# Loading the attention weights from ScalarE's queue, halving the query weights, splitting the probability-value product, and a new table of orders, in a one-core attention and MLP layer

## The chip, the cores and the metric

The kernel runs on one core of a Trainium2 chip. The metric is the device time of one execution in microseconds, median of the runs taken. One execution was also profiled: its span reaches from the first instruction of the program to the last.

## The reference

One layer over x of 4 x 1024 tokens of width 512, in float32. Attention has 16 query heads of 32, one shared key head and one value head, a rotary embedding on the first 16 dimensions of query and key, and a causal window of 128. Behind it stand a residual, a layer norm, a gated MLP of inner width 1536 whose weights are rounded to fp8, a second residual and a second layer norm.

```python
q, k, v = x @ Wq, x @ Wk, x @ Wv              # k, v: one head of 32; rope on q and k
scores = q k^T * 32**-0.5 + mask              # 0 <= i - j < 128
x = layernorm(x + softmax(scores) v @ Wo + bo)
gate = silu((x @ fp8(gate_w)) * gate_scale)
up = (x @ fp8(up_w)) * up_scale
x = layernorm(x + ((gate * up) @ fp8(down_w)) * down_scale)
```

## The kernel before

The tokens are cut into 16 groups of 256, each of two tiles of 128. For float32 accuracy most operands are held as a high and a low part (`xt_hi` and `xt_lo`, `wq_hi` and `wq_lo`), and a product is three TensorE passes or two.

The work of a group is cut into named steps, and every engine has its own list of them. On TensorE: XT (transposes x, two halves), Q (query projection, two halves of 24 matmuls), KV (keys and values), KT (transposes keys), S.a.r (scores of tile a, four heads r), PT.a.r (transposes probabilities), PV.a (40 matmuls, probabilities times values), WO.a (output projection), X1T.a, G.i and U.i (gate and up, chunk i of 12) and DN.i (down). On the other engines a step of the same name does what belongs to it:

- ScalarE: S copies the scores of the previous 128 keys to `prob`; E takes the exponentials; PT, XT, QH, KH, KT, O2 and X1T copy a high part out of PSUM; A1 is the tanh of the gate, B the high part of the hidden values.
- VectorE: S merges the scores (`copy_predicated`, signal `s_merged`) and takes the maximum; PT makes the low part of the transposed probabilities, PM the masked copy `ptc` of both parts; Q turns the queries; KV reads keys and values and turns the keys; A1 and A2 finish the hidden values; LN1, LNS, LN2, Y, YA, YS and YN are the layer norms.
- GpSimd: N divides the probabilities by their sums, QA and QH finish the query parts, B is the low part of the hidden values, XB adds the bias to the residual.
- SyncE issues the DMAs: LD loads x and two tables for the rotary embedding (`pos` and `turn`), QP writes the query parts to the scratch `q_bounce` in HBM, and QS reads them back, twice over, into `q_stack` on 128 partitions.

The three sorts of weights are prepared once. SW.n makes the high part on ScalarE and the low part on VectorE of the key (0), value (1), query (2) and output (3) weights. The MLP weights come in 36 chunks of 128x512 (C on SyncE), and each is rounded to fp8 values by WE (near values, VectorE), W (far values, ScalarE), WA (joins them, VectorE) and W on GpSimd.

Nothing is scheduled when the kernel runs: the lists are written out. `FIRST` holds, for each engine, the steps of the weights and of groups 0 to 2 until the pipeline is full; a step `S.0.0:1` is that of group 1. `ORDER` is one round: in round n, from 3 to 18, a step `PV.0:1` is that of group n-1. All rounds are the same list, without the steps of groups that don't exist. Engines meet only by semaphores, and each runs its list strictly in order. The waits that matter below are these, by what the TensorE step waits for:

- PV.a waits for `pt_masked` of all four PM of its tile, since its second half of 20 matmuls reads `ptc`.
- Q.0 waits until the last score of the group before is merged, since both use the PSUM tensor `pair`.
- G.i waits for A2.(i-2) of VectorE, since `gu` has two buffers.
- S.0.0 waits for the key copy (KT of ScalarE) and for the loads of `q_stack`.
- The first Q.0 waits for both halves of `xt_lo` and for the low part of the whole query weights (`w_lo` 3).

Group 0 has a start of its own: SyncE issues `ident`, x, `pos`, `turn`, the masks, the scales, the key, value and query weights, and then the chunks. TensorE begins with a transpose of the scales.

Of the kernel before, what the change touches and what calls it, by code (L numbers as in the profile page):

```python
# [49 lines left out]
WEIGHT_SCALE = (1.0, 1.0, SCALE, 1.0)  # L50
# [1099 lines left out]
```

## Time and profile before

| | |
|---|---|
| time, median of 3 | 1088.1 us (1087.81 to 1092.25) |
| the profiled execution | 1089.82 us, span 1088.0 us, mean granted TensorE clock 0.968 |
| TensorE matmuls busy | 981.7 us (90% of the span) |
| VectorE busy | 867.4 us (80%) |
| ScalarE busy | 599.4 us (55%) |
| GpSimd busy | 502.3 us (46%) |
| DMA | 96.44 MB, 32.8% of the engines' span |

The profiled execution took 1.7 us longer than the median, and 1.8 us of its time lie outside its span. Busy time of TensorE is the union of its matmuls. Because all rounds are the same list, one round shows what most of the span does; the start and the end are to be read by themselves. A clock of 1.00 is 2.4 GHz and 0.50 is 1.2 GHz.

### The profile page before, as it was taken

Reading aid. Unit: us, or ns where it says so; the run is one execution under the profiler, and the core shown is the slowest. Engines: PE = TensorE matmul, PEld = TensorE weight load, DVE = VectorE, ACT = ScalarE, POOL = GpSimd, SP = SyncE. Lnnn points to the kernel's source line nnn. Section 1 sums busy time; section 2 is a strip of 40 time slices with the busy share of each in tenths; the row PEclk is TensorE's granted clock in tenths of the full one; section 3 lists DMA queues with packets and bytes.
Section 4 is the critical chain, followed back from the end, with each engine's and each line's share of the span. In section 5 each row is a group of like instructions: output and inputs, shape, how many; then the busy total and the mean of one; then the engine's idle time right before and its main releaser. Section 6 shows DMA issues by size and latency. Waiting matters only on the chain.

```text
span 1088.0 us, 22385 instructions
## 1 busy us (share of the span) xinstructions
PE 981.7 (90%) x7841; PEld 809.6 (74%) x7841; DVE 867.4 (80%) x1636; ACT 599.4 (55%) x1884; POOL 502.3 (46%) x701
## 2 busy tenths in 40 slices
PE   1456799999999999999999999999999999999896
PEld 0344577878787887878787887878787887878575
DVE  4499698969788896979788897979788897978663
ACT  3255474647464664747464564747364564747331
POOL 0446264454536364454536364454526354454522
PEclk9658899999999999999999999999999999999998
DMA  7754606160513316160513416150512416140100
GB/s 205 170 164 133 165 1 152 40 153 2 157 36 99 93 44 149 40 153 1 148 44 92 100 41 153 40 152 2 142 50 84 110 40 152 38 119 1 40 7 33
DMA packets 82208, 96.44 MB, mean 89 GB/s; under 512 B 11288, under 2 KB 62896, under 8 KB 78000
## 3 DMA queue, kind: packets, MB, share of 16 engines
q1 hardware_dynamic: 82096, 95.02, 32.8%
q8 instruction: 62, 1.02, 0.4%
q14 instruction: 50, 0.41, 0.1%
HBM read 69.82 MB, written 25.17 MB: 87 GB/s over the span
## 4 chain that ended last, share of the span: by engine, by line
PE 44%; DVE 39%; issue 10%; ACT 3%; DMA 1%; POOL 1%; SPq 1%; DVEq 0%; POOLq 0%; ACTq 0%
PE down L704 9%; PE gu L690 7%; PE gu L691 7%; DVE prob L902 6%; DVE ptc L922 5%; PE turned L657 4%; DVE mlp_tmp L970 3%; DVE pt L915 3%; PE turned L635 3%; DVE mlp_tmp L964 3%; PE turned L553 3%; PE turned L554 3%; PE turned L555 3%; PE pair L622 2%; DVE top L905 2%
## 5 line engine op out<-in xcount | busy, mean ns | idle before, releaser
L1086 POOL TENSOR_TENSOR hid_lo<-mlp_tmp,hid_hi 128x256 fp32r<-128x256 f32 x192 | 153.4, 800 | 187.8 <-ACT hid_hi L812 187.4
L779 ACT ACTIVATE prob<-prob,top 128x128 f32<-128x128 f32 x512 | 198.5, 395 | 23.4 <-DVE top L905 23.3
L1077 POOL TENSOR_TENSOR prob<-prob,recip 128x512 f32<-128x512 f32 x128 | 144.0, 1129 | 139.0 <-DVE recip L910 138.6
L690 PE MATMUL gu<-x1t_hi,gate_q 128*128 128x256 f16 x768 | 179.7, 274 | 17.7 <-DVE mlp_tmp L970 17.6
L690 PE MATMUL gu<-x1t_hi,up_q 128*128 128x256 f16 x768 | 179.4, 274 | 0.0
L691 PE MATMUL gu<-x1t_lo,gate_q 128*128 128x256 f16 x768 | 178.8, 273 | 0.0
L691 PE MATMUL gu<-x1t_lo,up_q 128*128 128x256 f16 x768 | 178.8, 273 | 0.0
L786 ACT ACTIVATE pt<-turned 128x512 f16<-128x512 f32 x128 | 75.8, 592 | 160.0 <-PE turned L635 160.0
L704 PE MATMUL down<-down_q,hid_hi 128*128 128x512 f32 x384 | 157.8, 411 | 0.3 <-POOL hid_lo L1086 0.3
L704 PE MATMUL down<-down_q,hid_lo 128*128 128x512 f32 x384 | 150.8, 393 | 0.0
L964 DVE SCALAR_TENSOR_TENSOR mlp_tmp<-mlp_tmp,gu 128x256 f32<-128x256 f32 x192 | 79.4, 414 | 51.1 <-ACT mlp_tmp L806 49.3
L773 ACT ACTIVATE prob<-pair,pos 128x512 f32<-128x512 f32 x128 | 87.6, 684 | 59.0 <-PE pair L622 58.8
L806 ACT ACTIVATE mlp_tmp<-gu,half_g 128x256 f32<-128x256 f32 x192 | 89.7, 467 | 47.1 <-PE gu L691 47.1
L690 PEld LDWEIGHTS gu<-x1t_hi,gate_q 128*128 128x128 bf16 x768 | 75.1, 98 | 48.9 <-DVE mlp_tmp L970 35.6
L902 DVE COPY_PREDICATED prob<-seen_q,pair 128x512 f32<-128x512 uint8 x128 | 92.9, 726 | 21.9 <-ACT prob L773 21.5
L922 DVE TENSOR_TENSOR ptc<-pt,seen_h 128x1024 f16<-128x1024 f16 x128 | 106.6, 862 | 0.6
L622 PE MATMUL pair<-k_stack,q_stack 128*128 128x256 f32 x512 | 92.1, 304 | 14.8 <-DVE prob L902 9.9
L779 ACT ACTIVATION_READ_ACCUMULATOR prob<-prob,top 128x1 f32 x512 | 99.3, 194 | 0.0
L915 DVE SCALAR_TENSOR_TENSOR pt<-turned,pt 128x512 f16<-128x512 f32 x128 | 87.4, 683 | 13.0 <-ACT pt L786 11.4
L812 ACT ACTIVATE hid_hi<-mlp_tmp 128x256 fp32r<-128x256 f32 x192 | 78.9, 412 | 30.8 <-DVE mlp_tmp L970 21.4
L970 DVE SCALAR_TENSOR_TENSOR mlp_tmp<-gu,half_gu,mlp_tmp 128x256 f32<-128x256 f32 x192 | 92.0, 479 | 4.2 <-POOL hid_lo L1086 1.2
L622 PEld LDWEIGHTS pair<-k_stack,q_stack 128*128 128x128 f32 x512 | 75.8, 199 | 24.3 <-DVE prob L902 11.7
(106 smaller groups left out, 2231.8 us busy)
## 6 DMA issues: line engine op xcount, KB each, us to landing
q_stack<-q_bounce SPq DMA_DIRECT2D x128, 256.0 KB, 6.2
q_bounce<-q_parts SPq DMA_DIRECT2D x128, 128.0 KB, 2.0
xin<-in_L_attn_x SPq DMA_DIRECT2D x16, 512.0 KB, 8.9
x<-in_L_attn_x SPq DMA_DIRECT2D x16, 512.0 KB, 3.8
out<-x SPq DMA_DIRECT2D x16, 512.0 KB, 2.8
turn<-const_ident SPq DMA_DIRECT2D x16, 384.0 KB, 10.4
stage<-in_L_ffn_gate_w SPq DMA_DIRECT2D x12, 256.0 KB, 4.9
stage<-in_L_ffn_up_w SPq DMA_DIRECT2D x12, 256.0 KB, 4.6
```

The costliest lines, as they stand in the source:

```text
L622: last = nc.tensor.matmul(pair[:, n // 2, (n % 2) * 2 * P:(n % 2 + 1) * 2 * P], q_stack[:, a, HQ * r + n, :], keys, start=True, stop=True)
L690: nc.tensor.matmul(gu[:, i % 2, u, :], w[:, i, c, :], x1t_hi[:, c, :], start=(c == 0), stop=False)
L691: last = nc.tensor.matmul(gu[:, i % 2, u, :], w[:, i, c, :], x1t_lo[:, c, :], start=False, stop=(c == DC - 1))
L704: last = nc.tensor.matmul(down[:, a, :], part[:, i % HID, a * P:(a + 1) * P], down_q[:, i, :], start=(i == 0 and n == 0), stop=(i == IC - ...
L779: last = nc.scalar.activation(prob_of[a][:, h, :], prob_of[a][:, h, :], ACT.Exp, bias=top[:, h:h + 1], accum_out=total_of[a][:, h:h + 1])
L902: nc.vector.copy_predicated(p4, seen_q[:].unsqueeze(1).broadcast_to([P, HQ, P]), scores[:, :, 1, :]).then_inc(s_merged[0], 1)
L915: nc.vector.scalar_tensor_tensor(out=pt[:, r, 1, :, :].rearrange("p h n -> p (h n)"), in0=bank_c, scalar=P_SCALE, in1=pt[:, r, 0, :, :].re ...
L922: nc.vector.tensor_tensor(ptc[:, r, :, :, :].rearrange("p u h n -> p (u h) n"), pt[:, r, :, :, :].rearrange("p u h n -> p (u h) n"), seen_ ...
L964: nc.vector.scalar_tensor_tensor(out=silu_t[:, i % 2, :], in0=tanh_t[:, i % 2, :], scalar=1.0, in1=gu[:, i % 2, 0, :], op0=ALU.add, op1=AL ...
L970: nc.vector.scalar_tensor_tensor(out=hid_t[:, i % 2, :], in0=gu[:, i % 2, 1, :], scalar=half_gu[:, i:i + 1], in1=silu_t[:, i % 2, :], op0= ...
L1077: nc.gpsimd.tensor_tensor(p4, p4, recip_of[a][:, HQ * r:HQ * r + HQ].unsqueeze(2) .broadcast_to([P, HQ, P]), ALU.mult).then_inc(normalised ...
L1086: nc.gpsimd.tensor_tensor(hid_lo[:, i % HID, :], hid_t[:, i % 2, :], hid_hi[:, i % HID, :].bitcast(F32), ALU.subtract).then_inc(hid_split[ ...
```

## The change

Five things are changed together.

1. The loads of the query, key and value weights are issued by ScalarE, in this order, as its first instructions, and no longer by SyncE. SyncE issues x first and `ident` behind it.
2. x has its own signal (`x_in`, 16), apart from the tables (`t_in`, 32). XT waits for x alone; the VectorE steps that use the tables wait for `t_in`. The query weights are prepared in two halves, SW.2 and SW.3, with a signal for each; the output weights become SW.4. Q.0 waits for the first half and Q.1 for the second.
3. `q_bounce` is laid out by tile first, so that the high and low parts of a tile are 64 rows in a row, and `q_stack` is filled by two loads of 64 partitions for each tile in place of four of 32.
4. PV is cut in two steps of 20 matmuls each. PV multiplies the unmasked probabilities and waits for `pt_split`; PW multiplies the masked ones and waits for `pt_masked`.
5. The lists in `FIRST` and `ORDER` are others. The small VectorE steps of the masks and scales, which stood ahead of the lists, are now the step IN within `FIRST`.

```diff
-WEIGHT_SCALE = (1.0, 1.0, SCALE, 1.0)
+WEIGHT_SCALE = (1.0, 1.0, SCALE, SCALE, 1.0)
...
-        x_in = signal("x_in", 48)
+        x_in, t_in = signal("x_in", 16), signal("t_in", 32)
...
-        stacked = [signal(f"stacked{a}", 64) for a in range(TILES)]
+        stacked = [signal(f"stacked{a}", 32) for a in range(TILES)]
...
+        def query_half(w, c, half):
+
+            return w[:, c, half * 2 * P:(half + 1) * 2 * P].rearrange("p (d h) -> p d h", h=H)
...
                 sp.dma_start(xin[:], x_t[:, ts, :]).then_inc(x_in[0], 16)
-                sp.dma_start(pos[:, off % 2, :, :], rows_t[:, ts, :]).then_inc(x_in[0], 16)
+                if off == 0 and reg is None:
+                    sp.dma_start(ident[:], ident_d[:, 0:P]).then_inc(ident_in[0], 16)
+                sp.dma_start(pos[:, off % 2, :, :], rows_t[:, ts, :]).then_inc(t_in[0], 16)
...
-                    for u in range(4):
-                        sp.dma_start(q_stack[u * HD:(u + 1) * HD, a, :, :].bitcast(F32),
-                                     q_bounce[u % 2, a].rearrange("c e h n -> (c e) h n")).then_inc(stacked[a][0], 16)
+                    for u in range(2):
+                        sp.dma_start(q_stack[u * 2 * HD:(u + 1) * 2 * HD, a, :, :].bitcast(F32),
+                                     q_bounce[a].rearrange("v c e h n -> (v c e) h n")).then_inc(stacked[a][0], 16)
...
                     a, = args
-                    if off == 0 and reg is None and a == 0:
-                        pe.wait_ge(w_lo[0], 3)
+                    if off == 0 and reg is None:
+                        pe.wait_ge(w_lo[0], 3 + a)
...
+                    of = what == "PW"
+                    if of:
+                        wait(pe, pt_masked, g, 4 * a + 4)
+                    else:
+                        wait(pe, pt_split, g, 4 * a + 4)
...
-            step(("SW", 0), (None, 0))
-            step(("SW", 1), (None, 0))
+            for n, (dst, src) in ((2, (wq_stage, wq)), (0, (wk_stage, wk)), (1, (wv_stage, wv))):
+                nc.scalar.dma_start(dst, src.rearrange("(c p) n -> p c n", p=P)).then_inc(w_in[n][0], 16)
             act.wait_ge(zeroed[0], 1)
             run(act, "scalar", step)
```

Of the lists, this is the line of TensorE in `ORDER` that ends a round, before and after:

```diff
-        PT.0.1:1 S.1.2:1 DN.0:2 G.4:2 U.4:2 G.5:2 U.5:2 PT.0.2:1 DN.1:2 S.1.3:1 DN.2:2 KV:0 PT.0.3:1 Q.0:0 Q.1:0 G.6:2
-        U.6:2 PV.0:1 G.7:2 DN.3:2
+        U.4:2 XT.1:0 PT.0.1:1 DN.1:2 DN.2:2 S.1.2:1 G.5:2 U.5:2 KV:0 PT.0.2:1 S.1.3:1 G.6:2 U.6:2 PT.0.3:1 DN.3:2
+        Q.0:0 Q.1:0 PV.0:1 PW.0:1 G.7:2
```

The instructions that this moves are shown at three places. The first is the start of ScalarE's program. `prob` holds the unprepared query weights there and later the output weights, `kv_stage` those of key and value, `stage` a chunk, `turned` the transposed x. Before:

```order
L730 ACT_TABLE_LOAD
L730 ACTIVATE wkv<-kv_stage 128x4x32 x2
L730 ACTIVATE wq_hi<-prob 128x512 x4
L724 ACTIVATE far<-stage 128x512 x4
L737 ACTIVATE xt_hi<-turned 128x512 x2
L724 ACTIVATE far<-stage 128x512 x2
L754 ACTIVATE q_parts<-q_cos 128x512
```

After the change:

```order
L827 DMA prob<-in_L_attn_Wq 128x4x512
L827 DMA kv_stage<-in_L_attn_Wk 128x4x32
L827 DMA kv_stage<-in_L_attn_Wv 128x4x32
L742 ACT_TABLE_LOAD
L742 ACTIVATE wkv<-kv_stage 128x4x32 x2
L749 ACTIVATE xt_hi<-turned 128x512
L742 ACTIVATE wq_hi<-prob 128x256 x4
L736 ACTIVATE far<-stage 128x512 x2
L749 ACTIVATE xt_hi<-turned 128x512
L742 ACTIVATE wq_hi<-prob 128x256 x4
L771 ACTIVATE q_parts<-pair 128x512
L766 ACTIVATE q_parts<-q_cos 128x512
```

Three loads stand ahead of everything; the first copy of x stands ahead of the query weights and no longer behind all of them and four chunks; and the query weights are two blocks with the second copy of x between them.

The second place is the end of a round on VectorE (round 6; all rounds are alike). L915 is PT, L922 a PM, L886 and L888 are Q.0, L863 to L873 KV, L964 and L970 A1.5 and A2.5, for which TensorE's G.7 waits, L893 Q.1 and L929 O3.0. Before:

```order
L915 SCALAR_TENSOR_TENSOR pt<-turned,pt 128x512
L922 TENSOR_TENSOR ptc<-pt,seen_h 128x1024 x2
L886 TENSOR_TENSOR q_cos<-pair,turn 128x512
L888 TENSOR_TENSOR q_sin<-pair,turn 128x512
L922 TENSOR_TENSOR ptc<-pt,seen_h 128x1024 x2
L863 COPY kv_f<-turned 128x128
...
L873 TENSOR_TENSOR k_part<-k_part 128x2x16
L910 RECIPROCAL recip<-total 128x4
L964 SCALAR_TENSOR_TENSOR mlp_tmp<-mlp_tmp,gu 128x256
L970 SCALAR_TENSOR_TENSOR mlp_tmp<-gu,half_gu,mlp_tmp 128x256
L893 TENSOR_TENSOR q_parts<-pair,q_parts 128x512
```

After the change, where the line numbers are 27 higher:

```order
L942 SCALAR_TENSOR_TENSOR pt<-turned,pt 128x512
L949 TENSOR_TENSOR ptc<-pt,seen_h 128x1024 x3
L991 SCALAR_TENSOR_TENSOR mlp_tmp<-mlp_tmp,gu 128x256
L913 TENSOR_TENSOR q_cos<-pair,turn 128x512
L915 TENSOR_TENSOR q_sin<-pair,turn 128x512
L890 COPY kv_f<-turned 128x128
...
L900 TENSOR_TENSOR k_part<-k_part 128x2x16
L997 SCALAR_TENSOR_TENSOR mlp_tmp<-gu,half_gu,mlp_tmp 128x256
L956 SCALAR_TENSOR_TENSOR o_lo<-turned,o_hi 128x512
L920 TENSOR_TENSOR q_parts<-pair,q_parts 128x512
```

All PM of the tile stand ahead of Q.0, one of them already ahead of this piece; A1.5 stands ahead of Q.0; A2.5 is still behind KV.

The third place is TensorE in the same round, around G.7. L690 and L691 are a G or U (in the first rows U.6, in the last G.7), L657 the 40 matmuls of PV. Before:

```order
L690 MATMUL gu<-x1t_hi,up_q 128x256
L691 MATMUL gu<-x1t_lo,up_q 128x256
L657 MATMUL turned<-pt,v_parts 32x512 x20
L657 MATMUL turned<-ptc,vd_parts 32x512 x20
L690 MATMUL gu<-x1t_hi,gate_q 128x256
```

After the change, where L604 to L606 are the end of Q.1, L668 is PV and PW, and L702 is G.7:

```order
L604 MATMUL pair<-xt_hi,wq_hi 128x256
L605 MATMUL pair<-xt_hi,wq_lo 128x256
L606 MATMUL pair<-xt_lo,wq_hi 128x256
L668 MATMUL turned<-pt,v_parts 32x512 x20
L668 MATMUL turned<-ptc,vd_parts 32x512 x20
L702 MATMUL gu<-x1t_hi,gate_q 128x256
```

The 48 matmuls of Q.0 and Q.1 have moved from ahead of G.6 and U.6 to between them and PV, and the two halves of the product now have a wait each.

## Rows read from the trace of the kernel before

**Rows 1.** Busy time, granted clock and DMA by stretches of the span.

```profile
core 0: us, PE busy (x) PEld busy (x) DVE busy (x) ACT busy (x) POOL busy (x), PEclk, DMA share, GB/s
8.00:26.00 18.00, 2.40 (x9) 1.61 (x9) 10.32 (x20) 8.76 (x14) 1.35 (x2) 1.00 0.78 220
50.00:121.00 71.00, 41.60 (x251) 31.47 (x250) 58.57 (x100) 36.26 (x108) 34.68 (x43) 0.69 0.61 164
121.00:161.00 40.00, 37.41 (x297) 30.83 (x298) 37.15 (x70) 29.25 (x98) 18.75 (x19) 0.93 0.16 48
161.00:961.00 800.00, 777.33 (x6372) 646.31 (x6371) 665.49 (x1267) 465.25 (x1500) 385.34 (x539) 1.00 0.32 86
961.00:1088.00 127.00, 112.07 (x852) 88.99 (x850) 83.73 (x162) 52.21 (x154) 49.19 (x73) 0.97 0.15 40
```

**Rows 2.** Timeline of TensorE at round ends: start, duration, instruction, idle before.

```profile
468.43 0.28 PE L690 MATMUL gu<-x1t_hi,gate_q 128*128 128x256 f16 x1 [1.28 <-DVE mlp_tmp L970]
...
518.78 0.36 PE L601 MATMUL pair<-xt_hi,wq_hi 128*128 128x256 f32 x1 [0.30 <-DVE prob L902]
...
526.17 1.26 PE L657 MATMUL turned<-pt,v_parts 128*32 128x512 f16 x20
...
529.80 0.28 PE L690 MATMUL gu<-x1t_hi,gate_q 128*128 128x256 f16 x1 [1.29 <-DVE mlp_tmp L970]
```

**Rows 3.** Waits of TensorE from 200 to 1000: total, times, longest.

```profile
PE gu L690 <- DVE mlp_tmp L970: 16.8, 13, 1.4
```

**Rows 4.** Timeline of VectorE at the same round end.

```profile
519.87 1.28 DVE L922 TENSOR_TENSOR ptc<-pt,seen_h 128x1024 f16<-128x1024 f16 x2
...
523.06 2.37 DVE L922 TENSOR_TENSOR ptc<-pt,seen_h 128x1024 f16<-128x1024 f16 x2
...
526.34 1.04 DVE L870 TENSOR_TENSOR k_part<-kv_f,pos 128x32 f32<-128x32 f32 x1
...
529.26 0.48 DVE L970 SCALAR_TENSOR_TENSOR mlp_tmp<-gu,half_gu,mlp_tmp 128x256 f32<-128x256 f32 x1
```

**Rows 5.** Timeline around PV.1 and the key copy, several engines.

```profile
480.75 0.66 PE L635 MATMUL turned<-ident,prob 128*128 128x128 f32 x4
...
482.07 0.69 DVE L915 SCALAR_TENSOR_TENSOR pt<-turned,pt 128x512 f16<-128x512 f32 x1
...
482.60 0.39 ACT L763 ACTIVATE k_stack<-pair 128x256 fp32r<-128x256 f32 x1
...
482.80 0.92 DVE L922 TENSOR_TENSOR ptc<-pt,seen_h 128x1024 f16<-128x1024 f16 x1
...
486.64 0.60 ACT L792 ACTIVATE o_hi<-turned 128x512 fp32r<-128x512 f32 x1 [1.27 <-PE turned L657]
```

**Rows 6.** Timeline of the start, TensorE and ScalarE.

```profile
8.26 1.11 PE L573 MATMUL turned<-ident,xin 128*128 128x128 f32 x4
...
13.16 3.95 ACT L730 ACTIVATE wq_hi<-prob 128x512 fp32r<-128x512 f32 x4 [2.88 <-DMA prob<-in_L_attn_Wq]
...
19.09 0.57 ACT L737 ACTIVATE xt_hi<-turned 128x512 fp32r<-128x512 f32 x1
...
26.24 0.55 PE L601 MATMUL pair<-xt_hi,wq_hi 128*128 128x256 f32 x1 [3.27 <-DVE xt_lo L854]
```

**Rows 7.** DMA issues of the first 20 us: median us to landing.

```profile
prob<-in_L_attn_Wq SPq DMA_DIRECT2D x1, 1024.0 KB, 7.4
```

**Rows 8.** Timeline of the first scores: SyncE's queue and TensorE.

```profile
41.87 3.62 SPq L489 DMA_DIRECT2D q_stack<-q_bounce  x8
...
49.57 1.20 PE L622 MATMUL pair<-k_stack,q_stack 128*128 128x256 f32 x4 [3.88 <-DMA q_stack<-q_bounce]
```

**Rows 9.** Groups of VectorE from 50 to 121: busy, mean, idle before.

```profile
L841 DVE SCALAR_TENSOR_TENSOR grid<-far,near 128x512 bf16<-128x512 fp8e4 x19 | 15.5, 825 | 1.5 <-POOL up_q L1032 0.9 <-DVE near L832 0.4 <-ACT far L724 0.2
...
L832 DVE TENSOR_SCALAR near<-stage 128x512 fp8e4<-128x512 f32 x19 | 11.0, 601 | 0.0
```

**Rows 10.** Timeline of TensorE in round 16.

```profile
1013.67 1.79 PE L657 MATMUL turned<-pt,v_parts 128*32 128x512 f16 x20 [4.04 <-DVE ptc L922]
```

More of the change, by code:

```diff
@@ L476, in park_q @@
                     for a in range(TILES):
-                        sp.dma_start(q_bounce[v, a, 2 * half:2 * half + 2].rearrange("c e h n -> (e h) c n"),
+                        sp.dma_start(q_bounce[a, v, 2 * half:2 * half + 2].rearrange("c e h n -> (e h) c n"),
                                      q_parts[:, v, 2 * half:2 * half + 2, a * P:(a + 1) * P].bitcast(F32)).then_inc(parked[a][0], 16)
@@ L563, in step @@
                     half, = args
-                    wait(pe, x_in, g, 48)
+                    wait(pe, x_in, g, 16)
                     if half == 0:
@@ L615, in step @@
                         wait(pe, kt_copied, g, 1)
-                        wait(pe, stacked[a], g, 64)
+                        wait(pe, stacked[a], g, 32)
                     if r > 0 or a > 0:
@@ L637, in step @@
                     last.then_inc(pt_full[0], 1)
-                elif what == "PV":
+                elif what in ("PV", "PW"):
                     a, = args
-                    wait(pe, pt_masked, g, 4 * a + 4)
-                    if a == 0:
+                    of = what == "PW"
[3 more added lines that the diff above has]
+                        wait(pe, pt_split, g, 4 * a + 4)
+                    if of:
+                        pass
+                    elif a == 0:
                         wait(pe, vd_split, g, 1)
@@ L651, in step @@
                     prev = (here - 1) % 4
-                    terms = [(of, part, half) for of in range(2) for half in range(2) for part in range(PARTS - half)]
-                    for n, (of, part, half) in enumerate(terms):
+                    terms = [(part, half) for half in range(2) for part in range(PARTS - half)]
+                    for n, (part, half) in enumerate(terms):
                         v = vd_parts[:, here, part, :] if of else v_parts[:, prev, part, :]
@@ L656, in step @@
                             probs = (ptc if of else pt)[:, r, half, :, :].rearrange("p h n -> p (h n)")
-                            last = nc.tensor.matmul(turned[r * HD:(r + 1) * HD, 1, :], v, probs, start=(n == 0),
-                                                    stop=(n == len(terms) - 1), tile_position=(0, r * HD))
-                    last.then_inc(pv_done[0], 1)
+                            last = nc.tensor.matmul(turned[r * HD:(r + 1) * HD, 1, :], v, probs, start=(not of and n == 0),
+                                                    stop=(of and n == len(terms) - 1), tile_position=(0, r * HD))
+                    if of:
+                        last.then_inc(pv_done[0], 1)
                 elif what == "WO":
@@ L857, in step @@
                 elif what == "KV":
-                    wait(dve, x_in, g, 48)
+                    wait(dve, t_in, g, 32)
                     wait(dve, kv_full, g, 1)
@@ L881, in step @@
                     if half == 0:
-                        wait(dve, x_in, g, 48)
+                        wait(dve, t_in, g, 32)
                         wait(dve, q_full, g, 1)
```

162 lines of the change are left out of this document (80 added, 82 removed).

## The prediction

> **What bounds the kernel now.** I read the stretches first [rows 1]. From 161 to 961, thirteen rounds, TensorE is busy 777.33 of 800 us at a granted clock of 1.00, VectorE 665.49, ScalarE 465.25. So TensorE's own work sets the middle, and only its idle 2.8% can be had there. From 50 to 121, before the pipeline is full, TensorE is busy 41.60 of 71 us at a mean clock of 0.69, and VectorE 58.57: that is a chain of waits in which VectorE has the largest share. From 121 to 161 both are nearly full (37.41 and 37.15 of 40). The end, 961 to 1088, has 15 us of idle TensorE.
>
> Then I looked for the idle time of a round. G.7 begins at 468.43 and again at 529.80, so a round takes 61.37 us; ahead of it TensorE stands still for 1.29 us, and ahead of Q.0 for 0.30 us [rows 2]. The wait ahead of G.7 is always for A2 of VectorE, 13 times and 16.8 us in all [rows 3]. A round without both would take 59.8 us.
>
> Between Q.0 at 518.78 and PV at 526.17 stand 64 matmuls of 256 columns [rows 2], which makes 0.115 us each: 0.92 for a G or a U, 0.92 for a DN too (four of 512 columns, two units each), and PV's 40 take 529.80 - 1.29 - 526.17 = 2.34, so 1.17 for a half. I use these below.
>
> **The rounds.** No operation is added or taken away except that PV's halves have a wait each, so the question is what is late in the new order.
>
> At G.7: A2.5 ended at 529.74, and G.7 started 0.06 later [rows 2, 4]. TensorE's way from WO.1 to G.7 gains U.11, which moved behind WO.1, and DN.3, which moved ahead of G.7: 1.84 us more work. VectorE's way from LN1.1 to A2.5 gains A1.11 and A2.11 (0.48 each at most [rows 4]) and loses three reciprocals, which are small; I count 0.5. Net 1.3 us of relief against a wait of 1.29. There may be more: two PM took 1.28 us at 519.87 and 2.37 at 523.06, and the turn of the key 1.04 at 526.34 for 32 columns [rows 4]. In the new order no PM follows Q.0, so that excess of 1.09 us can go, or land on KV. So the wait goes, with 0 to 1.1 us to spare.
>
> Here a rule bears. The Trainium skill, SBUF — State Buffer, "Who interferes with whom", says that a VectorE instruction with two SBUF inputs and a GpSimd instruction that reads SBUF share one read interface, and one blocks until the other ends. By it the 1.09 us were a block by GpSimd's QA, and would pass to KV, whose turn reads SBUF twice: spare 0 and not 1.1, with the same sum.
>
> At Q.0: ahead of it stand, since S.1.3, DN.2, KV and PT before, and G.6, U.6, PT and DN.3 after, about as much. VectorE reaches S.1.3 behind one PM and one PT, no longer behind YN.1, PT, A2 and R. I take 0.2 of the 0.30 as gone.
>
> New waits: PV.1 stood far behind PT.1.3, and now only G.10 and U.10 stand between. PT.1.3 began at 480.75, its low part was there at 482.76, its mask at 483.72 [rows 5]. In the new list PM.1.2 comes in between, 0.64 us (half of the 1.28 [rows 4]). So the masks are ready 3.6 us after PT.1.3 begins. TensorE needs about 0.5 + 0.92 + 0.92 + 1.17 = 3.5 until PW.1, so it waits 0.1. PV.1 itself, at 2.3 with its part due at 2.0, doesn't. Then ScalarE: KT's copy now stands behind O2.1, so S.0.0 gets its keys 0.60 + 0.39 and some 0.1 of hand-over after PW.1 ends [rows 5], 1.1 us, where only G.11 (0.92) stands between: 0.2. I count 0.4 for both with hand-overs.
>
> Gain of a round: 1.29 + 0.2 - 0.4 = 1.1 us, 14 us over 13 rounds. Bounds: nothing (each removed wait comes back elsewhere), and 1.6 a round, 21 us.
>
> The stack loads carry the same bytes in half as many DMAs. In a round they aren't waited for: of TensorE's waits only those of rows 2 count. I put them at nothing. Their cover is the work from Q to S.0.0 of the next round; it shrinks by some 2 us because Q stands later. If the cover were gone, each us would cost 13.
>
> **The start.** TensorE begins to transpose at 8.26, but ScalarE copies the first half of x only at 19.09, because the query weights (landed at 13.16, 3.95 us of work) and four chunks stand ahead; Q.0 starts at 26.24 [rows 6]. In the new order x is copied first. The query weights landed 7.4 us after their issue [rows 7]. Issued at the start they share the engines with x, its tables and the masks, all in all 2.3 MB; at the 220 GB/s of [rows 1] that is 10.5 us, so with 2 us for start and landing they and the key and value weights are there between 9 and 14 us. I take 13.5, late in this range, since the small value weights are last in that queue and stand first in ScalarE's list. From there: XT.0 0.6, half of the weights 2.2, two chunks 1.1, and on VectorE a chunk 0.8, the low half 2.0, XT.1 0.7: 20.9. So Q.0 starts about 5 us earlier (bounds 2 and 9). From Q.0 to the first scores at 49.57 it is 23.3 us, mostly writing and reading q: eight loads are issued from 41.87, and the scores wait for four of them [rows 8]. One more chunk of 256 KB stands ahead of these loads: 0.5 to 1.2 us. **Term: -4.5 us (-1 to -8).**
>
> The Trainium skill speaks against a gain from the other queue: DMA: Bandwidth & Descriptors, "Issuing engines are not separate DMA queues", says that all DMAs end on the same 16 engines, and that a second issuer only saves issue time. By it, x and the weights slow each other, and what is left is the new order of the copies. That agrees with the sum, which rests on the copies and on shared engines.
>
> **The filling of the pipeline.** Between S.0.0 and PM.1.3 of group 0, VectorE has 5 near and 6 joining steps less (17 and 17 before, 12 and 11 after). They take 11.0 / 19 = 0.58 and 15.5 / 19 = 0.82 us [rows 9]: 7.8 us less. VectorE is busy 82% there, and the scores' way through ScalarE is the rest; I take half, 3.9. The steps come back: 2 and 2 (2.8 us) until A2.5 of group 0 and 2 and 3 behind, where both engines are nearly full [rows 1]. I take 2 us as lost. **Term: -2 us (-6 to +2).** The clock there can rise or fall with how full TensorE is (0.69, 0.93 [rows 1]); this is in the bounds.
>
> **The end.** In round 16 there are no XT, KV and Q, and PV.0 waits 4.04 us for the masks [rows 10]. In the new order PV.0 waits for the low part only, DN.3 stands ahead of it, and one PM is done earlier. That hides 1.17 and about 0.6. **Term: -2 us (-4 to 0).**
>
> **The sum.** -14 - 4.5 - 2 - 2 = -22.5 us. The profiled execution took 1089.8 us (span 1088.0), which gives 1067.3; the median of the runs is 1.7 us below it, so 1065.6, or 1066.
>
> **The rivals.**
> - *The rounds stay.* VectorE is busy 83% of a round and its list is strict; if the relief at G.7 is eaten by waits at PV.1, S.0.0 and within the round, only the other 8.5 us remain: 1080. For it speaks that relief and wait are equal (1.3 and 1.29); against it, that a PM less collides.
> - *The start gives nothing.* TensorE's first instruction needs the scales, which stand behind 1.1 MB of SyncE's loads that now share with 1.1 MB more. If this eats the 5 us, it is 1070, and 1072 if the filling gives nothing either.
> - *Neither:* 1086, no change.
> - *Slower, by collisions of VectorE and GpSimd.* A step that took 0.2 more or less by its size took 1.04 [rows 4]. New neighbours can collide more often. With 0.5 us of spare, three more such hits a round (2.7 us) between LN1.1 and A2.5 make TensorE wait 2.2 us: rounds of 62.5, +14 us, and with the other terms 1094. It decides from 2.3 us of new excess a round, where nothing is left of the gain. The page on SBUF of the Trainium skill named above is the rule for this case.
>
> **How the numbers follow.** The forecast, 1058 to 1072, has 0.50. That the start or the filling gives nothing (1070 to 1076) has 0.16, that the rounds stay (1076 to 1082.6) 0.17, better than 1058 0.03: faster by over 0.5% (5.4 us, about what can be told from no change here) 0.86. Neither: 0.08. Slower: 0.06. The range of 8 in 10 leaves out the last two cases and the best one: 1056 to 1083.
>
> **What would show it.** In the changed profile, G.7 should follow PW.0 without an idle time over 0.3 us, rounds should be 60.0 to 60.6 us apart, a small wait should stand ahead of PW.1 or S.0.0, Q.0 should start near 21 and the first scores near 45, and PV.0 of round 16 should wait less than 1 us. I would be wrong if VectorE falls behind within a round, so that S, G or PT wait for it in several places; if q_stack is late for S.0.0; or if the first transposes start after 13 us.

## The result: 1048 us where 1066 was forecast

The changed kernel took 1047.95 us (median of 4 runs, 1047.22 to 1048.61), the kernel before 1090.17 us (4 runs, 1087.81 to 1092.82). The ratio is 0.9612, with a 95% interval of 0.9582 to 0.9641: 3.9% faster, and 8 us below the lower end of the range. The profiled execution has a span of 1046.8 us (before 1088.0) at a mean granted clock of 0.968, as before.

TensorE was busy 974.9 us (93%), VectorE 834.5 us, where it had 867.4. These are the stretches of [rows 1] in the kernel after, with the same columns (here 961 to 1046.8 reaches to the end):

```profile
core 0: us, PE busy (x) PEld busy (x) DVE busy (x) ACT busy (x) POOL busy (x), PEclk, DMA share, GB/s
8.00:26.00 18.00, 8.73 (x44) 7.96 (x45) 9.31 (x19) 8.17 (x15) 0.73 (x1) 1.00 0.87 200
50.00:121.00 71.00, 48.41 (x283) 36.72 (x284) 56.16 (x100) 39.18 (x124) 32.98 (x43) 0.70 0.57 159
121.00:161.00 40.00, 37.12 (x300) 30.04 (x299) 36.88 (x73) 27.43 (x89) 23.29 (x25) 1.00 0.23 66
161.00:961.00 800.00, 799.29 (x6600) 674.30 (x6599) 662.33 (x1311) 479.48 (x1542) 381.07 (x550) 1.00 0.34 88
961.00:1046.80 85.80, 74.80 (x581) 59.27 (x579) 53.47 (x111) 34.79 (x106) 34.88 (x56) 0.97 0.07 25
```

In the 800 us from 161 TensorE stands still for 0.7 us, where it stood still for 22.7. Its waits from 200 to 1000 (total, times, longest) are these, where [rows 3] had 16.8 us:

```profile
PE turned L668 <- DVE ptc L949: 0.5, 1, 0.5
PE turned L668 <- DVE pt L942: 0.5, 1, 0.5
PE turned L556 <- DVE o_lo L956: 0.4, 1, 0.4
```

Each comes once; none belongs to a round. To see where 41.2 us went, I lay the starts of the same TensorE steps side by side (us from the span's start; the number behind the colon is the group):

```
              before    after    gained so far
Q.0:0          26.24    19.68     6.6
S.0.0:0        49.57    45.78     3.8
G.7:0         160.10   152.18     7.9
G.7:1         222.57   214.13     8.4
G.7:13        959.36   924.68    34.7
G.7:14       1017.52   977.07    40.5
DN.11:15     1077.67  1036.48    41.2
```

So start and filling gave 8.4 us (forecast 6.5), the twelve full rounds from G.7:1 to G.7:13 26.2 us, 2.19 each (forecast 1.1), and the end with its thinner round 6.5 us (forecast 2). The thirteenth full round, the first one, is counted with the filling here.

**What a round gained.** TensorE's steps follow each other without a gap, so the time from one step's first matmul to the next step's first is the full price of a step, wait of the next included. Means of 8 rounds, summed by kind of step; the middle columns are two experiments told below:

```
         before   masks first   five moves    after
PV, PW     5.91          4.80         4.55     4.55
PT         3.85          3.84         3.39     3.15
U         10.73         10.69        10.52    10.19
G         10.45         10.45        10.44    10.71
DN        11.81         11.81        12.04    11.88
WO         5.49          5.49         5.49     5.60
others    13.17         13.17        13.26    13.13
round     61.41         60.25        59.69    59.21
```

PV (with PW) fell by 1.36 us: the wait ahead of G.7, shown as 1.29 idle [rows 2]. PT fell by 0.70, of which 0.60 is the wait ahead of Q.0 (0.96 us from PT.0.3 to Q.0 before, 0.36 from PT.0.3 to DN.3 now), shown as 0.30 idle [rows 2]. All else together is -0.24 with the other 0.10 of PT: U and X1T have cheaper neighbours, G, XT and WO dearer ones. This is TensorE of the kernel after in the round that answers to [rows 2]:

```profile
501.01 0.60 PE L638 MATMUL turned<-ident,prob 128*128 128x128 f32 x4
501.37 0.48 PE L716 MATMUL down<-down_q,hid_hi 128*128 128x512 f32 x1
...
502.38 0.28 PE L604 MATMUL pair<-xt_hi,wq_hi 128*128 128x256 f32 x1
```

No idle time stands ahead of either. VectorE in the same place (answers to [rows 4]), and under it GpSimd:

```profile
502.89 1.89 DVE L949 TENSOR_TENSOR ptc<-pt,seen_h 128x1024 f16<-128x1024 f16 x3
504.69 0.41 DVE L991 SCALAR_TENSOR_TENSOR mlp_tmp<-mlp_tmp,gu 128x256 f32<-128x256 f32 x1
...
507.23 0.89 DVE L895 TENSOR_TENSOR k_part<-kv_f,pos 128x64 f32<-128x64 f32 x1
508.04 0.18 DVE L897 TENSOR_TENSOR k_part<-kv_f,pos 128x32 f32<-128x32 f32 x1
508.26 0.19 DVE L900 TENSOR_TENSOR k_part<-k_part 128x32 f32<-128x32 f32 x1
508.37 0.48 DVE L997 SCALAR_TENSOR_TENSOR mlp_tmp<-gu,half_gu,mlp_tmp 128x256 f32<-128x256 f32 x1
```

```profile
506.75 1.29 POOL L1079 TENSOR_TENSOR q_cos<-q_cos,q_sin 128x512 f32<-128x512 f32 x1 [5.49 <-DVE q_sin L915]
508.78 1.28 POOL L1084 TENSOR_TENSOR q_parts<-q_cos,q_parts 128x512 fp32r<-128x512 f32 x1 [0.74 <-ACT q_parts L766]
```

Between 508.04 and 508.78 GpSimd does nothing, and the two small turns of the key take 0.18 and 0.19 us. Three masks take 1.89 us, where before two of them took 2.37 [rows 4]. A2.5 ends at 508.85, 1.36 us ahead of G.7 at 510.21. Over all rounds (VectorE, 200 to 1000: busy, mean ns), before and then after:

```profile
L922 DVE TENSOR_TENSOR ptc<-pt,seen_h 128x1024 f16<-128x1024 f16 x104 | 84.9, 847 | 0.4
L985 DVE TENSOR_TENSOR x<-mlp_tmp,x 128x512 f32<-128x512 f32 x27 | 26.7, 990 | 0.0
L870 DVE TENSOR_TENSOR k_part<-kv_f,pos 128x32 f32<-128x32 f32 x13 | 13.5, 1042 | 0.0
L873 DVE TENSOR_TENSOR k_part<-k_part 128x32 f32<-128x32 f32 x13 | 8.5, 654 | 0.4
L868 DVE TENSOR_TENSOR k_part<-kv_f,pos 128x64 f32<-128x64 f32 x13 | 5.5, 420 | 0.4
L877 DVE TENSOR_TENSOR k_part<-k_part 128x128 f32<-128x128 f32 x13 | 3.4, 259 | 0.0
```

```profile
L949 DVE TENSOR_TENSOR ptc<-pt,seen_h 128x1024 f16<-128x1024 f16 x112 | 77.1, 719 | 0.0
L1012 DVE TENSOR_TENSOR x<-mlp_tmp,x 128x512 f32<-128x512 f32 x26 | 17.8, 684 | 0.0
L897 DVE TENSOR_TENSOR k_part<-kv_f,pos 128x32 f32<-128x32 f32 x13 | 2.3, 179 | 0.0
L900 DVE TENSOR_TENSOR k_part<-k_part 128x32 f32<-128x32 f32 x13 | 2.5, 192 | 0.4
L895 DVE TENSOR_TENSOR k_part<-kv_f,pos 128x64 f32<-128x64 f32 x13 | 11.6, 890 | 0.4
L904 DVE TENSOR_TENSOR k_part<-k_part 128x128 f32<-128x128 f32 x13 | 12.0, 920 | 0.0
```

The first four kinds became shorter on the same shapes, one of them almost six times, and the last two became longer: one of 128x64 in KV, which now runs beside GpSimd's QA, and one of 128x128 in KH. All six take both inputs from SBUF. Summed over all 16 groups the four lost 43 us and the two gained 14. This is most of the 33 us by which VectorE's busy time fell; it has no operation less.

### The profile page after: what moved, and what is told of

Same layout as the page of the kernel before. It is cut to its first block, busy times and chain, and to the rows that moved or that the text cites. A ratio compares the mean times of both kernels' runs of the same rounds, so it can differ in the third digit from the quotient of the medians.

```text
span 1046.8 us, 22331 instructions
## 1 busy us (share of the span) xinstructions
PE 974.9 (93%) x7841; PEld 813.7 (78%) x7841; DVE 834.5 (80%) x1640; ACT 598.3 (57%) x1888; POOL 486.3 (46%) x701
## 4 chain that ended last, share of the span: by engine, by line
PE 88%; DVE 4%; ACT 2%; issue 2%; DMA 1%; SPq 1%; POOL 1%; POOLq 0%; DVEq 0%; ACTq 0%
PE down L716 17%; PE gu L702 16%; PE gu L703 15%; PE turned L668 7%; PE pair L625 6%; PE turned L638 5%; PE pair L604 3%; PE turned L556 3%; PE pair L605 3%; PE pair L606 3%; PE turned L558 3%; PE turned L557 3%; PE turned L588 2%; PE turned L576 1%; PE turned L688 1%
## 5 line engine op out<-in xcount | busy, mean ns | idle before, releaser
L1099 POOL TENSOR_TENSOR hid_lo<-mlp_tmp,hid_hi 128x256 fp32r<-128x256 f32 x192 | 149.8, 784 | 230.8 <-ACT hid_hi L824 230.2
L1090 POOL TENSOR_TENSOR prob<-prob,recip 128x512 f32<-128x512 f32 x128 | 138.6, 1083 | 97.6 <-DVE recip L937 97.4
L702 PE MATMUL gu<-x1t_hi,gate_q 128*128 128x256 f16 x768 | 180.6, 275 | 1.7 <-DVE x1t_lo L983 1.3
L702 PE MATMUL gu<-x1t_hi,up_q 128*128 128x256 f16 x768 | 179.3, 274 | 0.0
L716 PE MATMUL down<-down_q,hid_hi 128*128 128x512 f32 x384 | 163.3, 425 | 0.3 <-POOL hid_lo L1099 0.3
L929 DVE COPY_PREDICATED prob<-seen_q,pair 128x512 f32<-128x512 uint8 x128 | 94.4, 737 | 10.9 <-ACT prob L785 10.3
L702 PEld LDWEIGHTS gu<-x1t_hi,gate_q 128*128 128x128 bf16 x768 | 75.2, 98 | 30.5 <-issue 19.4
L932 DVE TENSOR_REDUCE top<-prob 128x4 f32<-128x512 f32 x128 | 87.8, 686 | 4.4
```

What stands on the lines that cost most here:

```text
L702: nc.tensor.matmul(gu[:, i % 2, u, :], w[:, i, c, :], x1t_hi[:, c, :], start=(c == 0), stop=False)
L716: last = nc.tensor.matmul(down[:, a, :], part[:, i % HID, a * P:(a + 1) * P], down_q[:, i, :], start=(i == 0 and n == 0), stop=(i == IC - ...
L929: nc.vector.copy_predicated(p4, seen_q[:].unsqueeze(1).broadcast_to([P, HQ, P]), scores[:, :, 1, :]).then_inc(s_merged[0], 1)
L932: nc.vector.tensor_reduce(top[:, HQ * r:HQ * r + HQ], p4, AX_X, ALU.max, negate=True).then_inc(max_done[0], 1)
L1090: nc.gpsimd.tensor_tensor(p4, p4, recip_of[a][:, HQ * r:HQ * r + HQ].unsqueeze(2) .broadcast_to([P, HQ, P]), ALU.mult).then_inc(normalised ...
L1099: nc.gpsimd.tensor_tensor(hid_lo[:, i % HID, :], hid_t[:, i % 2, :], hid_hi[:, i % HID, :].bitcast(F32), ALU.subtract).then_inc(hid_split[ ...
```

## The experiments

Theory A, as I formed it from these rows: a round is set by how soon VectorE reaches A2.5, and this by the order of Q, the masks and A1.5 and by what GpSimd does beside KV; the separate wait of the two halves of PV pays only where PV stands close behind PT; the start's gain comes from the order of the copies and from the halves, not from the queue. The rivals: single parts (the late Q, the split) do it alone, or it is spread over the many other places of the new order. Rounds are in us, TensorE's G.7 to G.7, mean of 10. Ratios are to the kernel before, run beside each kernel. Of the lists, the diffs show only the steps around a move.

**PV waits for the masks again**, in the changed kernel. At PV's first wait:

```diff
-                        wait(pe, pt_split, g, 4 * a + 4)
+                        wait(pe, pt_masked, g, 4 * a + 4)
```

> The changed kernel, but PV waits for the masks (pt_masked) like PW, as before the change; order and everything else as changed. Theory A (the split is needed where PV stands close behind PT, and the order does the rest): PV.0 of a round still doesn't wait, since its masks are done about 3 us ahead of it; PV.1 waits 0.8 to 1.0 us in each of 13 rounds, about 12 us, and group 0 and round 16 add 2 to 3: 1060 to 1064 us. Theory B (the split is what removes the long wait of a round): both PV wait, 2 us or more a round: 1074 us or more. Theory C (the split gives nothing, other engines have room): 1048 to 1050.

1064.47 us (1063.48 to 1067.23), ratio 0.9764 (0.9741 to 0.9787), round 60.16, half a microsecond above Theory A's range. The split is worth 16.5 us in the new order. Some 12 of them are at PV.1: from U.10 to PV.1 it takes 1.90 us in every full round, where the changed kernel takes 0.97. PV.0 waits in no full round. Its waits of TensorE from 200 to 1000:

```profile
PE turned L668 <- DVE ptc L949: 13.5, 14, 2.3
```

**The split alone**, in the kernel before. PV waits for `pt_split`, and for `pt_masked` ahead of its 21st matmul:

```diff
-                    wait(pe, pt_masked, g, 4 * a + 4)
+                    wait(pe, pt_split, g, 4 * a + 4)
...
+                        if n == len(terms) // 2:
+                            wait(pe, pt_masked, g, 4 * a + 4)
```

> The kernel before, with only the waits of PV split: its first 20 matmuls wait for pt_split, the others for pt_masked. Order as before. Theory A (the split pays only where TensorE stands right behind PT): nothing in the rounds, where PV.0 finds its masks ready and PV.1 stands 2.9 us behind PT.1.3; 1 to 3 us less at the long wait of round 16: 1086 to 1089. Rival (the split is the gain): at least 12 us less, 1078 or below.

1087.36 us, ratio 0.9977 (0.9962 to 0.9992), round 61.38. In the old order nothing of a round waits for the masks; it gains where they were waited for, 1.6 us in round 16 and 3.1 at G.7:0. So the split's 16.5 us belong to the pair of split and order.

**Q late**, in the kernel before, on TensorE alone:

```diff
-        DN.2:2 KV:0 PT.0.3:1 Q.0:0 Q.1:0 G.6:2
-        U.6:2 PV.0:1 G.7:2 DN.3:2
+        DN.2:2 KV:0 PT.0.3:1 G.6:2 U.6:2
+        Q.0:0 Q.1:0 PV.0:1 G.7:2 DN.3:2
```

> The kernel before, with only one thing moved in each round: Q.0 and Q.1 stand behind G.6 and U.6 on TensorE, as in the changed order. Theory A (VectorE's list is what the long wait follows): VectorE waits for Q.0 ahead of two masks, KV and A2.5, all of these come 1.2 us later, and so does G.7: the wait for Q.0 goes (0.6 us), the one for G.7 grows, 1100 to 1108 us. Rival (TensorE's order alone removes the waits): rounds of 60 to 60.8, 1070 to 1080.

1106.58 us, ratio 1.0143 (1.0119 to 1.0166), round 62.61: slower. VectorE's masks stand behind its Q.0, so the wait moved to PV, and G.7's stayed (the releaser named in the first row, in KV, is the VectorE work right behind the masks):

```profile
PE turned L657 <- DVE kv_f L865: 21.4, 13, 2.0
PE gu L690 <- DVE mlp_tmp L970: 17.7, 13, 1.4
```

**The masks ahead of Q.0**, on VectorE alone, **and both together**:

```diff
-        PT.0.3:1 PM.0.0:1 PM.0.1:1 Q.0:0 PM.0.2:1 PM.0.3:1 KV:0
+        PT.0.3:1 PM.0.0:1 PM.0.1:1 PM.0.2:1 PM.0.3:1 Q.0:0 KV:0
```

> The kernel before, with only one thing moved in each round: VectorE makes the masks PM.0.2 and PM.0.3 ahead of Q.0 in place of behind it. They then fill 0.7 us in which VectorE idles, and don't meet GpSimd's QA. Theory A (the wait of G.7 comes from VectorE's order and from its collisions with GpSimd): the two masks take 1.3 us and not 2.4, A2.5 ends 1.5 to 2.2 us earlier, the wait ahead of G.7 is gone, rounds of 60.0 to 60.3, 1068 to 1074 us. Rival (the collision only passes to KV, whose steps grow by as much): A2.5 ends 0.7 us earlier at most, rounds of 60.7 or more, 1079 or above.

> The kernel before with both moves of a round: Q.0 and Q.1 behind G.6 and U.6 on TensorE, and PM.0.2 and PM.0.3 ahead of Q.0 on VectorE. Theory A (only both together, with more work of TensorE ahead of G.7, reach full rounds): no wait at Q.0, about 1 us left at G.7, rounds near 60.4, 1072 to 1078 us. Rival (two moves are the whole gain of the rounds): rounds of 59.2 to 59.5, 1058 to 1063.

Masks alone: 1075.29 us, ratio 0.9858 (0.9831 to 0.9886), round 60.25; the round is as Theory A had it, the time 1.3 us above its range. Both: 1086.61 us, ratio 0.9972 (0.9957 to 0.9987), round 61.07, where Theory A had said 60.4 and 1072 to 1078 us, so here it failed. Parts that change a round by +1.21 and -1.15 us change it by -0.33 together. What I had missed stands in KV: it took 3.5 us in both of these kernels, where it had 2.7 before. Of the masks' excess of 1.09 us, 0.8 had not gone but passed to the key. And with Q late as well, KV, A1.5 and A2.5 all stand behind a Q.0 that comes 1.2 us later (2.16 us from PT.0.3 to Q.0, and 0.94 with the masks alone), so G.7 waits again: 20.2 us, 14 times.

**GpSimd's N beside KV**, put there in the changed kernel, to see this block alone:

```diff
-        B.4:2 QA:0 QH:0 XB:1 N.1.0:1 N.1.1:1
+        B.4:2 QA:0 N.1.0:1 N.1.1:1 QH:0 XB:1
```

On VectorE R.1.0 and R.1.1 (the reciprocals of the sums, which N needs) move ahead of A1.5.

> The changed kernel, but in each round GpSimd does N.1.0 and N.1.1 right behind QA, as before the change (and VectorE the two reciprocals that they need ahead of A1.5). Theory A (a part of the gain is that no N runs beside KV of VectorE): KV takes 3.3 to 3.6 us and not 1.9, A2.5 uses up its 1.4 us of spare and G.7 waits 0.2 to 0.6 us, rounds of 59.5 to 59.8, 1051 to 1056 us. Rival (the order of GpSimd doesn't matter to TensorE): rounds of 59.2, 1047 to 1049.

1052.77 us, ratio 0.966 (0.9637 to 0.9683), round 59.52, as Theory A had it: KV takes 3.5 us, and G.7 waits 0.3 us a round. VectorE and then GpSimd of this kernel:

```profile
508.23 0.89 DVE L895 TENSOR_TENSOR k_part<-kv_f,pos 128x64 f32<-128x64 f32 x1
509.04 1.04 DVE L897 TENSOR_TENSOR k_part<-kv_f,pos 128x32 f32<-128x32 f32 x1
510.12 0.96 DVE L900 TENSOR_TENSOR k_part<-k_part 128x32 f32<-128x32 f32 x1
511.00 0.47 DVE L997 SCALAR_TENSOR_TENSOR mlp_tmp<-gu,half_gu,mlp_tmp 128x256 f32<-128x256 f32 x1
```

```profile
507.75 1.29 POOL L1079 TENSOR_TENSOR q_cos<-q_cos,q_sin 128x512 f32<-128x512 f32 x1 [5.49 <-DVE q_sin L915]
509.00 2.04 POOL L1090 TENSOR_TENSOR prob<-prob,recip 128x512 f32<-128x512 f32 x2
```

The three turns end at 509.12, 510.08 and 511.08, each within 0.1 us of the end of one GpSimd instruction (509.04; the pair of N at about 510.02 and at 511.04). A VectorE instruction of 0.18 us waits out a GpSimd instruction of 1 us. The Trainium skill, SBUF — State Buffer, "Who interferes with whom", says that a VectorE instruction with two SBUF inputs contends with a GpSimd instruction that reads SBUF, and that the port pair they share is an exclusive lock. The trace agrees with it.

**Three moves**, in the kernel before: both together, and GpSimd's N.1.0 and N.1.1 behind QH and B.4:

```diff
-        QA:0 N.1.0:1 N.1.1:1 B.3:2 QH:0 B.4:2 XB:1
+        QA:0 B.3:2 QH:0 B.4:2 N.1.0:1 N.1.1:1 XB:1
```

> The kernel before with three moves in a round: Q.0 and Q.1 behind G.6 and U.6 on TensorE, PM.0.2 and PM.0.3 ahead of Q.0 on VectorE, and N.1.0 and N.1.1 behind QH and B.4 on GpSimd, no longer right behind QA. Theory A (these three places are the gain of the rounds): KV takes 1.9 to 2.2 us, A2.5 ends 1.3 us or more earlier than with two moves, no wait over 0.3 us is left, rounds of 59.3 to 59.7, 1062 to 1069 us. Rival (the rest of the new order is needed too): rounds of 60.3 or more, 1076 or above.

1084.58 us, ratio 0.9943 (0.992 to 0.9965), round 61.09: as put, Theory A failed. B.3 and QH took N's place beside KV (524.08 to 526.14), and KV still took 3.53 us. So it is not enough that N goes: another GpSimd step in its place blocks KV as long.

**Five moves**, in the kernel before: the three, then B.3 ahead of QA, and A1.5 out of KV's way on both engines. TensorE's line is that of Q late; what the expectation calls the keys' normalisation is the turn of the key.

```diff
-        B.3:2 E.1.2:1 QH.0:0 QH.1:0 KH:0 A1.5:2 B.4:2
+        B.3:2 E.1.2:1 A1.5:2 QH.0:0 QH.1:0 KH:0 B.4:2
...
-        PM.0.0:1 PM.0.1:1 Q.0:0 PM.0.2:1 PM.0.3:1 KV:0 R.1.2:1 A1.5:2 A2.5:2
+        PM.0.0:1 PM.0.1:1 PM.0.2:1 PM.0.3:1 A1.5:2 Q.0:0 KV:0 R.1.2:1 A2.5:2
...
-        QA:0 N.1.0:1 N.1.1:1 B.3:2 QH:0 B.4:2 XB:1
+        B.3:2 QA:0 QH:0 B.4:2 N.1.0:1 N.1.1:1 XB:1
```

> The kernel before with five moves in the order of a round: TensorE's PT.0.3 and Q.0 trade places with DN and its neighbour as in the changed kernel, the mask products PM.0.2 and PM.0.3 stand ahead of VectorE's Q.0, A1.5 stands ahead of VectorE's Q.0 and of ScalarE's QH.0, and GpSimd's B.3 stands ahead of QA while N.1.0 and N.1.1 stand behind QH and B.4. Theory A (the keys' normalisation is slow only while GpSimd works on SBUF tiles beside it, and A1.5 must be out of its way): KV takes at most 2.3 us, A2.5 ends before TensorE is ready for G.7, G.7 waits for nothing in the steady rounds, the rounds come to near 59.5 us and the kernel to 1063 to 1068 us. Rival (the rest of the new order, some dozens of other places, makes the gain): rounds stay at 60.3 us or more and the kernel at 1076 us or more.

1067.36 us (1064.92 to 1069.49), ratio 0.9789 (0.9771 to 0.9807), round 59.69. Theory A holds in the place that it names: KV took 1.86 us, and VectorE stands as in the changed kernel:

```profile
519.01 0.89 DVE L868 TENSOR_TENSOR k_part<-kv_f,pos 128x64 f32<-128x64 f32 x1
519.83 0.18 DVE L870 TENSOR_TENSOR k_part<-kv_f,pos 128x32 f32<-128x32 f32 x1
```

With five moves the old kernel has 1.7 of the 2.2 us a round, both removed waits in full. Its rows of the steady waits show 0.2 us left, ahead of a PT (2.6 us, 13 times); the other 0.3 us go by the table above mostly to the neighbours of U and PT. The last two moves came together. Against three moves, Q.0 to the end of A2.5 on VectorE fell from 6.4 to 3.5 us: 1.67 in KV, and the other 1.2 because A1.5, with the 0.65 us that it waited for ScalarE, stands elsewhere. The wait of G.7 that they removed was 1.6 us a round, so by this estimate KV's part alone would about cover it and A1.5's would not; neither was tried alone.

**The key copy ahead of O2.1**, on ScalarE of the changed kernel (`KT:0 O2.1:1` for `O2.1:1 KT:0`), for the one new wait.

> The changed kernel, but in each round ScalarE copies the transposed keys (KT) ahead of O2.1 in place of behind it. Theory A (TensorE is the only bound, and S.0.0 stands 0.16 us late in each round because of this copy): the step G.11 to S.0.0 takes 0.88 us in place of 1.04, and the total is 2 us less, 1046. Rival (this small gap hides something else of the same length, such as the change from float16 to float32 products): no difference.

1047.12 us, ratio 0.9601 (0.9579 to 0.9623), round 59.18, no difference from the changed kernel, as the rival had it. From G.11 to S.0.0 it was 0.80 us and not 1.04, but the scores and WO.1 behind them became 0.22 longer (0.58 to 0.69, 2.75 to 2.86), since the output's high part is now the late one.

**The start.** In the kernel before, the first copy of x goes ahead of the query weights and chunks on ScalarE (`XT.0` ahead of `SW.2`) and of the chunks on VectorE, and the second goes ahead of two of the chunks; no halves, no other queue.

> The kernel before, with only the start reordered: ScalarE copies the first half of x ahead of the query weights, and the second half behind two chunks; VectorE likewise. All loads as before. Theory A (the start gains by the order of these copies): Q.0 starts at 20 to 21 and not 26.2, the first scores 5 us earlier, and 4 to 6 us remain in the total: 1083 to 1086. Rival (VectorE's chunk work bounds the filling, and the early start is lost there): Q.0 starts early, but G.7 of group 0 comes less than 2 us earlier, 1087 or above.

1088.92 us, ratio 0.9984 (0.997 to 0.9999), where Theory A had said 1083 to 1086: it failed, and the time is the rival's. Q.0 started at 24.5, not at 20 to 21, since the low part of the whole weights (4.2 us) stands ahead of the second copy of x. The order alone gives 1.7 of the 6.6 us at Q.0 and 1.5 at G.7:0; the rest must come from the halves or from the other places of the new start, which were not tried apart.

In the changed kernel, the loads of the weights go back to SyncE, behind the scales; and apart from this, four stack loads of 32 partitions for two of 64:

```diff
+                sp.dma_start(dst, src.rearrange("(c p) n -> p c n", p=P)).then_inc(w_in[n][0], 16)
...
-                nc.scalar.dma_start(dst, src.rearrange("(c p) n -> p c n", p=P)).then_inc(w_in[n][0], 16)
```

> The changed kernel, but SyncE issues the key, value and query weights, in this order, behind the scales, as before. Theory A (the start gains by the order of ScalarE's copies, and the queue gives little): the query weights land near 13 us, TensorE starts near 8, Q.0 starts near 20 (19.7 in the changed kernel), total 1047 to 1050. Rival (the early landing of the query weights is the gain at the start): Q.0 starts near 24 to 25, total 1052 to 1054.

> The changed kernel, but q_stack is filled by four loads of 32 partitions for each tile, as before. Theory A (these loads are never waited for in a round, since the first tile's land 3.8 us ahead of S.0.0): within 0.1% of the changed kernel, 1047 to 1049; only the first scores may start up to 1 us earlier or later. Rival (fewer, larger loads carry part of the gain): at least 4 us more, 1052 or above.

> The changed kernel with two of its parts undone: the attention weights are issued by SyncE behind the scales, and q_stack is filled by four loads of 32 partitions. Theory A (neither part carries any of the gain, and the loads on ScalarE's queue cost the start about 2 us): rounds of 59.2, 1044 to 1046 us. Rival (the 2 us seen with each undone alone are scatter of the start): 1047 to 1049.

> The changed kernel again, beside its variant with the weights' loads on SyncE's queue and four stack loads, on one chip. Theory A (the loads on ScalarE's queue cost the start 2 to 3 us): 2 to 3 us above the variant, near 1047.5. Rival (the difference seen was scatter between chips and executions): within 1 us of it.

> The changed kernel with the attention weights' loads on SyncE's queue behind the scales and with four stack loads instead of two. Theory A (the loads on ScalarE's queue cost the start 2 to 3 us, the count of stack loads nothing): near 1045, 2 to 3 us below the changed kernel on the same chip, with the first scores near 43.3 us and rounds of 59.2 us. Rival (scatter): within 1 us of the changed kernel.

| | median us | ratio (95%) | S.0.0:0 | G.7:0 | round |
|---|---|---|---|---|---|
| changed | 1047.95 | 0.9612 (0.9582 to 0.9641) | 45.8 | 152.2 | 59.21 |
| changed, again | 1047.87 | 0.9611 (0.9598 to 0.9624) | 44.2 | 151.3 | 59.20 |
| four stack loads | 1047.19 | 0.9604 (0.958 to 0.9628) | 43.5 | 150.9 | 59.20 |
| loads on SyncE | 1045.75 | 0.959 (0.9568 to 0.9611) | 43.5 | 149.2 | 59.20 |
| both | 1044.62 | 0.9587 (0.9566 to 0.9608) | 43.3 | 147.9 | 59.20 |
| both, again | 1045.39 | 0.9597 (0.9579 to 0.9616) | 41.7 | 149.1 | 59.20 |

The loads on SyncE came out 1.3 us below Theory A's 1047 to 1050; the other totals are as it had them. The count of the stack loads does nothing in a round. The loads on ScalarE's queue give nothing, and more likely cost 2 to 3 us: the two rows "again", which were run side by side, are 2.5 us apart. This is not shown beyond doubt, as the intervals of the ratios overlap; but G.7:0 starts at 147.9 to 149.2 in the three profiled executions without them and at 150.9 to 152.3 in the six with them (the three above, and those of PV, N and the key copy). TensorE's first rows, changed and then "both, again":

```profile
11.22 0.27 PE L722 MATMUL gu<-ident,x 24*128 24x24 f32 x1 [11.22 <-DMA x<-in_L_ffn_up_scale]
11.42 1.11 PE L576 MATMUL turned<-ident,xin 128*128 128x128 f32 x4
...
19.68 0.55 PE L604 MATMUL pair<-xt_hi,wq_hi 128*128 128x256 f32 x1 [4.55 <-DVE xt_lo L881]
```

```profile
7.74 0.27 PE L724 MATMUL gu<-ident,x 24*128 24x24 f32 x1 [7.74 <-DMA x<-in_L_ffn_up_scale]
7.94 1.11 PE L578 MATMUL turned<-ident,xin 128*128 128x128 f32 x4
...
18.34 0.55 PE L606 MATMUL pair<-xt_hi,wq_hi 128*128 128x256 f32 x1 [6.25 <-DVE xt_lo L881]
```

TensorE's first instruction, which needs the scales, starts 3.5 us later when the weights share the DMA engines with them. "Both" is the fastest kernel of this study.

## Why the prediction was wrong

It failed in the size of the rounds' term, and a second time in the end's; the direction was right.

- **The step that failed, the gain of a round: 1.29 + 0.2 - 0.4 = 1.1 us.** The runs showed 1.36 + 0.60 + 0.23 = 2.19. The new waits of 0.4 were only the one at the keys, 0.24 (1.04 us from G.11 to S.0.0, and 0.80 with the key copied first), and cheaper neighbours, which the prediction did not count, more than paid for it; the 0.23 is what they leave. The wait at Q.0 went whole; I had let 0.2 of it go by a comparison of lists, and had taken its size from shown idle time (0.30), where start to start it was 0.60. Rounds of 59.8 us "without both waits" should have been 59.4 by start to start.
- **At G.7: relief 1.3, spare 0 to 1.1.** The spare was 1.36 us, more than the bound. I had the masks' excess (1.09) going, or passing to KV. It went, and of KV's own (2.71 to 1.86) 0.85 us went too, because GpSimd's next instruction after QA now waits 0.74 us for ScalarE and N stands behind XB. I had looked at VectorE's order alone where GpSimd's decides; the experiments with N beside KV, three and five moves show this place. A2.5 came 2.72 us earlier against TensorE (the wait of 1.36 and the spare of 1.36), and 1.94 of them are blocks that went (1.09 and 0.85). The prediction had named new blocks only as a way to be slower.
- **PW.1: a wait of 0.1.** None: the masks were ready 0.2 us ahead of PW.1. **S.0.0: 0.2** was near (0.24), but removing it gave nothing, since the wait moved behind to WO.1.
- **The stack loads at nothing** was right (four in place of two: 0.9604 against 0.9612, rounds alike).
- **The start: -4.5.** -3.8 at the first scores, -6.6 at Q.0. The weights landed by 10.5 and not 13.5 us, but TensorE's first instruction waited to 11.22 for the scales, where it had started at 8.06, as the rival had it; the two nearly cancel, so the term came out near by luck. That the queue itself gives nothing was right; that it more likely costs 2 to 3 us was not foreseen.
- **The filling: -2** was -4.6 (G.7:1 gained 8.4, S.0.0 3.8; 0.5 of it is the first full round), within its bounds.
- **The end: -2 (-4 to 0).** -6.5, outside. Round 16 became 58.2 - 52.4 = 5.8 us shorter. PV.0's wait of 4.04 [rows 10] did not shrink by 1.17 and 0.6; it went down to these two:

```profile
974.07 1.26 PE L668 MATMUL turned<-pt,v_parts 128*32 128x512 f16 x20 [0.48 <-DVE pt L942]
...
975.87 1.26 PE L668 MATMUL turned<-ptc,vd_parts 128*32 128x512 f16 x20 [0.54 <-DVE ptc L949]
```

  And I had not priced what the wait had cost behind itself. Windows of TensorE before, around that wait (busy, granted clock, DMA share, GB/s):

```profile
1010.00:1014.30 4.30, 0.63 (x12) 1.00 0.40 122
1014.30:1017.70 3.40, 3.40 (x34) 0.50 0.01 2
```

  After an idle of 4 us the clock stood at 1.2 GHz for 3.4 us, in which half of that time, 1.7 us, was lost: from PV.0 to G.7 it took 3.85 us there, and 2.3 in other rounds without the wait ahead of G.7. After the change the clock stays at 1.00 through that place. Most of the rest is a wait of 0.64 us ahead of a PT at 1007.25, which also went. The split alone took 1.6 us off this round, the full order 5.8.
- **The rivals and the range.** No rival came. "Better than 1058" had only 0.03, because I bounded a round's gain by its two shown waits (1.6 us); in the event two of the four terms, rounds and end, came out beyond their bounds together.

Left open: which neighbours of U and PT give the last 0.3 to 0.5 us of a round, and what of the filling's 4.6 us comes from fewer weight steps and what from the order, and what of the start's gain comes from the halves; none of these was tried.

## What to carry to other kernels

Price a wait by the time from step start to step start against the same pair without a wait; shown idle time was short by 0.07 and 0.30 us here. Before judging a new order of VectorE, lay GpSimd's order beside it: a small VectorE instruction with two SBUF inputs cost here what the GpSimd instruction beside it still had to run. And parts of an order don't add: Q late +1.2, masks first -1.15, both -0.3, with GpSimd and A1.5 moved too -1.7 us a round.

## What the runs showed of the hardware

- The turn of the key, 128x32 with two SBUF inputs, takes 179 ns alone and 1042 ns beside GpSimd; a whole KV takes 1.86 us when only its first product (0.89 us) runs beside a GpSimd instruction, and 2.7 to 3.5 us when more of it does.
- Loads issued 0.7 to 1.7 us after the start by a second engine landed the query weights 5 us earlier (8.15 against 13.07 us) and x 3.2 us later (7.92 against 4.70), with nothing gained in the end. The Trainium skill, DMA: Bandwidth & Descriptors, "Issuing engines are not separate DMA queues", says that the loads of all issuers run on the same 16 engines; the trace agrees with it.
- ScalarE's table load, which ran at 0.7 us before, started only at 9.06 us in the changed kernel, behind its first wait for a load, and took 1.28 us there. With the loads back on SyncE it still came late (7.85 us in "both, again"), so it is not the queue that puts it there:

```profile
9.06 1.28 ACT L742 ACT_TABLE_LOAD   x1 [9.06 <-DMA kv_stage<-in_L_attn_Wk]
```
